# Issuing the first norms and the routing of a feed-forward layer inside the attention before it

**Profiler page.** The page is one execution under the profiler, slowest core; times in us unless marked ns, Lnnn a source line. Parts: engine busy times, 40 slices in busy tenths (PEclk is TensorE's granted clock), DMA queues, the critical chain, the costliest instruction groups (busy, mean ns, idle before and its releaser), DMA issues. The chain is left out here.

```text
span 740.3 us, 15878 instructions
## 1 busy us (share of the span) xinstructions
PE 555.9 (75%) x5293; PEld 452.5 (61%) x5294; DVE 494.2 (67%) x1317; ACT 368.1 (50%) x926; POOL 390.7 (53%) x496
## 2 busy tenths in 40 slices
PE   2894998748999963489998266999805799983696
PEld 1683988725777742257777264788702577763595
DVE  4976566658988797499886660455455998866132
ACT  2361755334878620357876032555403687850363
POOL 5723333257775410577744673366616886537144
PEclk9996899955999975569999578999955899995699
DMA  4194000099940000993000112222130000012231
GB/s 138 44 337 165 1 1 0 1 154 167 164 67 2 2 0 0 210 229 78 2 2 1 34 53 60 59 79 73 45 113 0 1 18 2 15 31 100 72 96 42
DMA packets 58021, 49.20 MB, mean 66 GB/s; under 512 B 5256, under 2 KB 52046, under 8 KB 57947
## 3 DMA queue, kind: packets, MB, share of 16 engines
q1 hardware_dynamic: 53262, 39.81, 25.1%
q0 software_dynamic: 3872, 7.40, 2.9%
q10 hardware_dynamic: 816, 1.07, 0.5%
HBM read 20.19 MB, written 28.13 MB: 65 GB/s over the span
## 5 line engine op out<-in xcount | busy, mean ns | idle before, releaser
L906 POOL TENSOR_TENSOR at_exps<-at_exps,at_rtotal 128x1232 f32<-128x1232 f32 x48 | 107.9, 2248 | 70.8 <-DVE at_rtotal L962 70.5
L975 ACT ACTIVATE at_pT<-banks 77x512 f32<-77x512 f32 x192 | 103.9, 590 | 31.1 <-PE banks L1025 31.1
L1025 PE MATMUL banks<-ident,at_exps 128*77 128x128 f32 x768 | 109.0, 287 | 6.8 <-ACT at_pT L975 5.7
L1025 PEld LDWEIGHTS banks<-ident,at_exps 128*77 128x77 f32 x768 | 88.4, 153 | 33.7 <-issue 26.0
L948 DVE TENSOR_REDUCE at_mx<-banks 128x16 f32<-128x1232 f32 x48 | 68.9, 1436 | 43.4 <-PE banks L1075 43.3
L954 DVE TENSOR_TENSOR at_exps<-banks,at_mx 128x616 f32<-128x616 f32 x96 | 72.3, 795 | 1.6
L961 DVE TENSOR_REDUCE at_total<-at_exps 128x16 f32<-128x1232 f32 x48 | 68.5, 1426 | 2.6 <-ACT at_exps L1011 2.6
L1011 ACT ACTIVATE at_exps<-at_exps 128x616 f32<-128x616 f32 x96 | 64.3, 718 | 6.0 <-DVE at_exps L954 6.0
L1579 POOL DMA_INDIRECT gf_y_rows<-gf_y,gf_target x46 | 45.2, 983 | 40.5 <-DVE gf_y L1699 27.2
L1072 PE MATMUL banks<-at_k_wide,at_qT 32*128 32x308 f32 x384 | 47.0, 564 | 24.0 <-DVE at_exps L954 24.0
L1032 PE MATMUL banks<-at_pT,at_v_wide 77*32 77x128 f32 x1536 | 62.8, 282 | 0.0
(11 more groups left out here) (397 smaller groups left out, 1362.0 us busy)
## 6 DMA issues: line engine op xcount, KB each, us to landing
gf_scratch<-blank SPq DMA_DIRECT2D x19, 520.0 KB, 13.4
sf_scratch<-blank SPq DMA_DIRECT2D x9, 1028.0 KB, 18.9
gf_rows<-gf_scratch SPq DMA_DIRECT2D x23, 130.0 KB, 2.2
sf_rows<-sf_scratch SPq DMA_DIRECT2D x19, 128.5 KB, 2.1
raw_L_W<-in_L_ffn_W SPq DMA_DIRECT2D x1, 2048.0 KB, 10.0
L_W<-in_L_ffn_W SPq DMA_DIRECT2D x2, 1024.0 KB, 13.2
at_exps<-gf_y_rows SPq DMA_DIRECT2D x4, 512.0 KB, 5.6
L_We<-in_L_ffn_We SPq DMA_DIRECT2D x1, 1024.0 KB, 5.8
```

What stands on the lines that cost most here:

```text
L906: p_.tensor_tensor(e[:, :, :], e[:, :, :], spread(rtotal[n % 2][:, :], 2, S), ALU.mult).then_inc(probs_ready, 1)
L975: s.activation(pT[:, Q4 * k:Q4 * k + Q4, :], b_pT[k % 2][0:S, :], ACT.Copy).then_inc(pT_ready, 1)
L1025: last = m_.transpose(b_pT[k % 2][0:S, T * i:T * i + T], exps[n % EB][:, Q4 * k + i, :], r.ident[:, :])
```

**Old kernel.**

| | before |
|---|---|
| median of 3 runs | 744.31 us |
| the profiled execution | 742.01 us, span 740.3 us |
| TensorE, VectorE, GpSimd, ScalarE busy | 75%, 67%, 53%, 50% |
| mean granted TensorE clock | 0.85 |
| attention of layer 1: last reciprocal of VectorE ends; first norm of the quantised stage begins | 245.1; 251.1 us |
| attention of layer 2: last reciprocal ends; first scatter begins; last scatter ends | 391.0; 411.8; 453.6 us |
| attention of layer 3: last reciprocal ends; first scatter begins; last scatter ends | 647.2; 664.8; 685.3 us |
| layer 3: last tile of x written by TensorE; positions of the last group placed | about 662.9; 679.9 us |

**Task.**

```python
def _layernorm(x, axis=-1, eps=1e-05):
    m = jnp.mean(x, axis=axis, keepdims=True)
    v = jnp.var(x, axis=axis, keepdims=True)
    return (x - m) / jnp.sqrt(v + eps)
...
x = x + _L1_xcond_ref(_layernorm(x, axis=-1), ctx_1024, ...)   # 16 heads of 8, 77 keys, softmax
x = x + _L1_ffn_ref(_layernorm(x, axis=-1), ...)    # FP6 quantised linear, blocks of 32 values
x = x + _L2_xcond_ref(_layernorm(x, axis=-1), ctx_1024, ...)
x = x + _L2_ffn_ref(_layernorm(x, axis=-1), ...)    # gating = softmax(X @ Wg + bg); top 2 of 8 experts
x = x + _L3_xcond_ref(_layernorm(x, axis=-1), ctx_1024, ...)
x = x + _L3_ffn_ref(_layernorm(x, axis=-1), ...)    # argmax(x @ Wr + br) of 4 experts
```

**Modification.** Statistics of the first 8 tiles (layer 1) or 12 tiles (layers 2 and 3) are taken one tile per attention step from step 6, the reciprocal deviations by GpSimd at steps 11, 14 and 17, and the normalising of group 0 (layers 2 and 3: groups 0 and 1) by VectorE two tiles at a time at steps 12, 14 (15, 16). The router's transposes, matmuls and ranks are issued by TensorE at the ends of steps 15 to 18. Constants of the sort are made by VectorE at step -1.

```diff
@@ -257,6 +257,12 @@
     def take_moments(self, order, p, tiles):
         for k, x in enumerate(tiles):
             ins = self.nc.vector.bn_stats(self.stats[:, p, k, :], x)
+        self.gather_moments(order, p, ins)
...
+    def take_stats(self, p, k, x):
+        return self.nc.vector.bn_stats(self.stats[:, p, k, :], x)
+
+    def gather_moments(self, order, p, ins):
         order.settle(ins)
         for k in range(self.n):
             ins = self.nc.vector.bn_aggr(self.moments[:, p, k, :], self.stats[:, p, k, :])
...
+    def apply_one(self, p, k, o, x):
+        return self.nc.vector.tensor_scalar(o, x, self.moments[:, p, k, 0:1], self.rstd[:, p, k:k + 1], ALU.subtract, ALU.mult)
...
-    def gpsimd_in_drain(self, pool):
+    def vector_in_fill(self, dve):
         pass
 
+    def vector_in_step(self, dve, t):
+        pass
+
+    def gpsimd_in_step(self, pool, t):
+        pass
...
+    def scalar_past_front(self, act, step):
...
@@ -909,8 +927,7 @@
                         after(pool, scores_psum, n - 1)
                         p_.tensor_tensor(k_wide[n % 2][:, :, :], spread(kT[:, n, :], 1, Q4), spread(r.mask4[:, :], 2, S),
                                          ALU.mult).then_inc(k_wide_ready, 1)
-                    if t == NB + 1:
-                        following.gpsimd_in_drain(pool)
+                    following.gpsimd_in_step(pool, t)
...
@@ -963,6 +980,9 @@
                     n = t + 5
                     if valid(n) and n % G == 0:
                         moments(n // G)
+                    if t == -1:
+                        following.vector_in_fill(dve)
+                    following.vector_in_step(dve, t)
...
@@ -975,7 +995,7 @@
                     s.activation(pT[:, Q4 * k:Q4 * k + Q4, :], b_pT[k % 2][0:S, :], ACT.Copy).then_inc(pT_ready, 1)
 
                 for t in STEPS:
-                    if t > NB:
+                    if t >= NB:
                         following.scalar_in_drain(act, t - NB)
...
                         last = s.activation(r.x[:, n, :], b_front[:, YY], ACT.Copy)
                     if t >= -3:
                         last.then_inc(front_taken, 1)
+                    if t >= NB:
+                        following.scalar_past_front(act, t - NB)
...
@@ -1083,7 +1105,7 @@
                         pe.wait_ge(v_wide_ready, m + 1)
                         weigh(m, 0)
                         weigh(m, 1)
-                    if t > NB:
+                    if t >= NB - 1:
                         following.tensor_in_drain(pe, t - NB)
...
     class Quantized(Following):
+        def __init__(self):
+            self.order = Chain(nc.vector, order_s, sem("settled"))
+
+        def vector_in_step(self, dve, t):
+
+            n = t - 6
+            if 0 <= n < 2 * G:
+                x_final(dve, n)
+                last = norm.take_stats(n // G, n % G, r.x[:, n, :])
+                if n % G == G - 1:
+                    norm.gather_moments(self.order, n // G, last)
+            if t in (12, 14):
+                dve.wait_ge(norm.rstd_ready, 1)
+                for k in range(t - 12, t - 10):
+                    last = norm.apply_one(0, k, tokens[0][:, k, :], r.x[:, k, :])
+                if t == 14:
+                    last.then_inc(normalised, 1)
+
+        def gpsimd_in_step(self, pool, t):
+            if t in (11, 14):
+                n = (t - 11) // 3
+                norm.take_rstd(pool, n, n)
+
         def gpsimd(self, pool):
-            for n in range(NG):
+            for n in range(2, NG):
                 norm.take_rstd(pool, n % 2, n)
...
-            order = Chain(nc.vector, order_s, sem("settled"))
+            order = self.order
...
-            moments(0)
-            moments(1)
             for n in range(NG):
                 act = acts[n % 2]
-                dve.wait_ge(norm.rstd_ready, n + 1)
-                after(dve, xdT_psum, n - 1)
-                norm.apply(n % 2, [tokens[n % 2][:, k, :] for k in range(G)], [r.x[:, n * G + k, :] for k in range(G)]).then_inc(normalised, 1)
+                if n > 0:
+                    dve.wait_ge(norm.rstd_ready, n + 1)
+                    after(dve, xdT_psum, n - 1)
+                    norm.apply(n % 2, [tokens[n % 2][:, k, :] for k in range(G)], [r.x[:, n * G + k, :] for k in range(G)]).then_inc(normalised, 1)
...
     class Gated(Following):
+        def __init__(self):
+            self.order = Chain(nc.vector, order_s, sem("settled"))
+
+        def vector_in_fill(self, dve):
+            v, link = nc.vector, self.order.link
+            link(v.tensor_scalar(lane2[:, :], r.lane[:, :], float(K), None, ALU.mult))
+            v.tensor_scalar(sort.rows[:, :, D], r.iota128[:, 0:NB], float(K * T), lane2[:, 0:1], ALU.mult, ALU.add)
+            link(sort.constants(v))
...
@@ -1562,8 +1615,26 @@
             for i in range(NG):
                 sp.wait_ge(pairs_loaded[i], 16)
 
-        def gpsimd_in_drain(self, pool):
-            for i in range(NG - 1):
+        def vector_in_step(self, dve, t):
+
+            n = t - 6
+            if 0 <= n < 3 * G:
+                x_final(dve, n)
+                last = norm.take_stats(n // G, n % G, r.x[:, n, :])
+                if n % G == G - 1:
+                    norm.gather_moments(self.order, n // G, last)
+            if t in (12, 14, 15, 16):
+                i, k = (0, t - 12) if t < 15 else (1, 2 * (t - 15))
+                dve.wait_ge(norm.rstd_ready, i + 1)
+                for k in range(k, k + 2):
+                    n = i * G + k
+                    last = norm.apply_one(i, k, sort.rows[:, n, 0:D], r.x[:, n, :])
+                if k == G - 1:
+                    last.then_inc(xn_ready, 1)
+
+        def gpsimd_in_step(self, pool, t):
+            if t in (11, 14, 17):
+                i = (t - 11) // 3
                 norm.take_rstd(pool, i, i)
...
-            moments(0)
-            moments(1)
-            moments(2)
-            normalise(0)
-            normalise(1)
             shift(0)
             normalise(2)
             choose(0)
...
         def scalar_in_drain(self, act, step):
-            if step == 2:
-                self.take_xnT(act, 0)
-            if step == 3:
-                self.take_xnT(act, 1)
+            if step < 3:
+                self.take_xnT(act, step)
+
+        def scalar_past_front(self, act, step):
+            if step in (1, 2):
+                self.take_exps(act, step - 1)
...
-            self.take_exps(act, 0)
-            self.take_xnT(act, 2)
-            self.take_exps(act, 1)
...
         def tensor_in_drain(self, pe, step):
-            if step == 1:
+            if step == -1:
                 scores_done(pe)
                 pe.wait_ge(r.big_loads, 16 * BIG_LOADS)
                 self.turn_xn(pe, 0)
+            if step in (0, 1):
+                self.logit(pe, step)
+                self.turn_xn(pe, step + 1)
+            if step == 1:
+                self.rank(pe, 0)
             if step == 2:
-                self.logit(pe, 0)
-                self.turn_xn(pe, 1)
+                self.logit(pe, 2)
+                self.rank(pe, 1)
...
-            self.logit(pe, 1)
-            self.turn_xn(pe, 2)
-            self.rank(pe, 0)
-            self.logit(pe, 2)
-            self.rank(pe, 1)
             self.rank(pe, 2)
...
     class Switch(Following):
+        def __init__(self):
+            self.order = Chain(nc.vector, order_s, sem("settled"))
+
+        def vector_in_fill(self, dve):
+            v, link = nc.vector, self.order.link
+            v.memset(logits[:, :, :], -3.0e38)
+            v.tensor_scalar(sort.rows[:, :, 2 * D], r.iota128[:, 0:NB], float(T), r.lane[:, 0:1], ALU.mult, ALU.add)
+            link(sort.constants(v))
+
...
+        def vector_in_step(self, dve, t):
+
+            n = t - 6
+            if 0 <= n < 3 * G:
+                x_final(dve, n)
+                last = norm.take_stats(n // G, n % G, r.x[:, n, :])
...
+        def gpsimd_in_step(self, pool, t):
+            if t in (11, 14, 17):
+                i = (t - 11) // 3
                 norm.take_rstd(pool, i, i)
...
         def gpsimd(self, pool):
@@ -1943,7 +2032,7 @@
                 pool.wait_ge(x_copied[i], 16)
                 pool.wait_ge(placed, i + 1)
                 sort.scatter(g_, i, scattered)
-                if i == 0:
+                if i == 1:
                     norm.take_rstd(pool, NG - 1, NG - 1)
...
-            moments(0)
-            moments(1)
-            moments(2)
-            normalise(0)
-            normalise(1)
             choose(0)
             normalise(2)
             place(0)
             choose(1)
             place(1)
+            choose(2)
             moments(3)
-            choose(2)
             place(2)
             normalise(3)
             choose(3)
@@ -2035,14 +2116,11 @@
...
         def scalar_in_drain(self, act, step):
-            if step == 2:
-                self.take_xnT(act, 0)
-            if step == 3:
```

(30 more changed lines are left out.)

**After the run.** The edit cost 1.9% of the run time.

The kernel after takes 757.42 us (median of 4 runs, 755.96 to 759.06) against 743.35 us before (4 runs): a ratio of 1.0188, 95% interval 1.0156 to 1.022. It is slower by 14 us, far outside the predicted 727 to 744 us. The number of instructions is the same, 15878.

The account below looks back on a forecast made before the run. Three seams between attention and feed-forward stage were taken to set the end where the change acts: 744.3 less 3 us (layer 1) and 4.5 us (layer 2) plus 1 us (layer 3) gave 737.8; predicted 737.5 us, 727 to 744 in 8 of 10.

Parts of the forecast that it names:

- The hold itself: At two steps of layer 1 and four each of layers 2 and 3, norms hold VectorE 2.1 us beyond idle time.
- 4, 7 and 7 us late: How much later VectorE was to leave the attention in layers 1, 2 and 3, because of the held norms.
- the three seams: Passages from attention to feed-forward stage in layers 1, 2 and 3, to give 4, 9 and 4.5 us if nothing was held.
- 3, 4.5 and -1 us left: Net gains forecast for layers 1, 2 and 3 after the holds; the minus is a cost of 1 us in layer 3.
- That costs 1 us in layer 3: Layer 3, attention's end: TensorE's ranks wait for VectorE and delay the last tiles of x, net cost 1 us.
- 3 us are left in layer 1: Layer 1, start of the feed-forward stage: VectorE bounds it, and 3 us of gain remain after the held norms.
- 4.5 us are left in layer 2: Layer 2: GpSimd's nearly gapless 32 scatters start earlier, the first near 407 us, and the end gains 4.5 us.
- The slower side: Layer 3: TensorE waits for the ranks, last tiles of x 8 us later, about 749 us; slower by over 0.5% had 0.08.
- What the change can give: All moved work vanishing in VectorE's idle 0.7 us per step: 4, 9 and 4.5 us from the seams, 727 us.

**Why the prediction was wrong.**

The main cause of the 14 us: the norms that were moved into the attention stand right behind the reciprocal that releases GpSimd's 2.25 us scaling, and that scaling holds them. A pair of norms that takes 0.6 us takes 2.5 to 3.0 us there. With the norms moved by a few lines, behind the subtractions (and the last pair with them from step 16 to step 15), the kernel took 729.8 us, against 757.4 us with them behind the reciprocal and 742.6 to 743.4 us before the change.

- **The hold itself was foreseen and sized rightly.** The prediction read it from a small constant that took 2.23 us while the scaling ran, and put 2.1 us beyond the idle time on each step with a norm. Measured: 2.60 us a pair at most steps and 3.01 us at step 12, against 0.6 us free, and VectorE left the third attention about 6 us late once the later start of the layer is taken off (656.4 less 3.0, against 647.2), where 7 us were forecast. The Trainium skill, "SBUF — State Buffer", section "SBUF: two separate sides", says that VectorE and GpSimd share one pair of ports, that VectorE takes it only in a two-port mode or with two inputs in SBUF, and that whoever starts first holds it for its whole instruction. The trace agrees for the norm (up to 2.34 us for one tile beside a 2.25 us scaling), though the two start within 0.01 us of each other and no row shows the norm's mode; four tiles' statistics, with one input each, took 0.81 us together beside a scaling, as they do alone, which fits the same sentence.
- **From the hold to the sum there is a step without working.** Four holds of 2.1 us are 8.4 us and not 7. And 4, 7 and 7 us late, taken straight off the 4, 9 and 4.5 us that the three seams were to give, leave 0, 2 and -2.5 us, about 745 us in all; the prediction had 3, 4.5 and -1 us left and gave no reason for the difference. Part of the forecast gain stands on this.
- **"That costs 1 us in layer 3" was the step that failed: it cost 12.3 us.** The prediction let TensorE wait and priced the wait, but not what the wait does to TensorE's clock. TensorE idled 2.43 us for the last held pair and then ran 23 us at half clock (1.2 GHz), busy 22.6 of them; eight transposes took 1.91 us for 1.04. With 16 useless transposes put into that gap the kernel took 746.4 us instead of 757.4, and layer 3 was 10.2 us shorter in its profile. So some 10 of layer 3's 12 us are the clock, set off by the hold, and what is left with the clock kept, 2.1 us, is near the forecast 1 us. The Trainium skill, "TensorE: Matmul & The Clock Gate", section "What's actually happening", calls the low clock the default that activity lifts. The fall after idling agrees; that the clock stayed down for 23 us with TensorE busy for 22.6 of them does not.
- **"3 us are left in layer 1" failed for a reason that the prediction had named.** It said that TensorE begins to bind if more than 4 us are won, and took TensorE's time there as fixed. The held norms at steps 12 and 14 (3.0 and 2.5 us) moved it: VectorE left the attention some 4 us late, as forecast, TensorE idled 1.82 us, worked at half clock for some 7 us, and began the stage's own work at 264.1 instead of 257.8 us. A 128x16 step of the quantiser, which now ran beside the last scaling, took 2.37 us instead of 0.17. VectorE then waited 3.1 us for TensorE, and the point where layer 2 begins came 2.3 us later. The size is loose: two more runs, one with TensorE's gap of layer 3 filled and one with the routing of layers 2 and 3 put back, have the same instructions up to there, and reached it 0.5 us earlier and 1.6 us later than the kernel before. So the 3 us did not come; whether anything was lost in layer 1 stays open.
- **"4.5 us are left in layer 2" came in part at the first scatter and not at the last.** The first came 3 us earlier, but the prediction took the run behind it as gapless. GpSimd waited 4.0 us for the moments of the last group, which VectorE takes only after it has placed group 2; and for that VectorE had waited 3.6 us for ScalarE's exponentials, which stand behind the last tile of x, itself about 10 us late. The layer lost 0.7 us.
- **The slower side was named, at 749 us, and given 0.08.** Its mechanism, TensorE waiting in the drain and the last tiles of x coming late, is what happened, but the wait was for the norms of group 1, not for the ranks, and the last tile of layer 3 came 17 us late and not 8, most of it by the clock (with the gap filled it came 7 us late). Putting the routing back to its late places, with the norms still held, gave 753.2 us, only 4.3 us better, so the loss does not rest on the ranks (some 4 us of what was left there came from the last group's deviations, which GpSimd now computes behind eight scatters; this part was read from the trace and not tested).
- **What the change can give was near.** 4, 9 and 4.5 us were named for the three seams if nothing was held. With the norms behind the subtractions the profile has 3.3, 7.1 and 2.3 us (parts of 294.0, 249.7 and 183.9 us against 297.3, 256.8 and 186.2): 12.7 of 17.5. In layer 1 the 128x16 step of the quantiser still took 2.13 us beside the last scaling; in layer 2 GpSimd still waited 2.57 us for the last moments.

**What to carry to other kernels.**

Filling an engine's idle time is a question of which other engine is at work in it: look at what the other engine of a shared port runs at that moment, not only at the length of the gap, and put the filling where that engine is idle; here the same norms cost 0.6 us behind the subtractions and 2.5 to 3.0 us behind the reciprocal. When work of the next stage is threaded into TensorE's list, every wait it brings has two prices, the wait and the clock after it, and the second can be the larger: a wait of 2.43 us cost some 10 us here. And a run of back-to-back issues that starts earlier gains only as far as its later items are ready earlier too.

**What the runs showed of the hardware that was not expected.**

After one idle stretch of 2.43 us TensorE's granted clock was 0.50 for 23 us in which TensorE was busy 22.6 us; in layer 2 of the same execution a like stretch of 2.44 us cost one set of eight transposes at 1.91 us, and the next set took 1.04 us again. So equal idle stretches had very unequal prices, and no row shows why. The matmul durations bear the granted clock out in both places.

Beside GpSimd's 2.25 us scaling, VectorE's norms (two operands per partition, float32, SBUF to SBUF) and a 128x16 step of the quantiser were held (up to 2.34 us), while the statistics of four tiles (0.81 us together, from 585.10, with a scaling from 585.26 to 587.51) and aggregates of 128x6 (0.38 us for four) went through. GpSimd's 1.0 us power over 128x4 did not visibly hold the norms that ran beside it in the kernel before (8 tiles in 2.18 us, none over 0.41 us). So what GpSimd runs decides whether a norm waits, not only that it runs.
